# An AdaLN block: the projection stage reordered around a modulation row, and the other modulation rows made inside full attention

### What does this kernel compute?

```python
mod = (_silu(L0_c) @ L0_wmod).reshape(L0_c.shape[0], 6, 1, -1)
sa, ca, ga, sb, cb, gb = (mod[:, 0], mod[:, 1], mod[:, 2], mod[:, 3], mod[:, 4], mod[:, 5])
ga = (2 * (ga >= 0) - 1) * jnp.maximum(jnp.abs(ga), 0.25)
gb = (2 * (gb >= 0) - 1) * jnp.maximum(jnp.abs(gb), 0.25)
h = _layernorm(x, axis=-1) * (1 + ca) + sa
x = x + ga * attention(h)            # q = h @ wq.T, k = h @ wk_a.T @ wk_b.T, v = h @ wv_a.T @ wv_b.T,
                                     # 16 heads of 16, rotary q and k, softmax over all keys, @ wo.T
h = _layernorm(x, axis=-1) * (1 + cb) + sb
x = x + gb * ffn(h)                  # two layers of windowed attention and a gated MLP
return x
```

### What was edited?

In `projections`: scale and shift are made as one row of 512 (silu(c) is the stationary operand, two products), ScalarE copies the row out, and four small transposes turn it into columns. The rotation of wk_b goes from VectorE to GpSimd. VectorE rotates wq before it normalizes the second chunk of x, and TensorE turns that chunk after q of the first chunk instead of before it. The load of `rope` is behind that of the first two modulation blocks, and the loads of the second chunk of x, wo and the rest of `wmod` are issued once those blocks have arrived. In the second chunk k and v come ahead of picking the first chunk's keys, and the banks of the last picks differ. The four other modulation rows leave the projections; their 8 products stand one in each half step from step 52 on in `full_attention`, in a row slot of their own; the guard of the gates is four steps later and copies them out of PSUM first; the multiplication into wo is two steps later and behind a `divide`. The values of the second group of heads are loaded after the first maxima are sent instead of before. The lists of the two layers behind are unchanged.

```diff
+        pRow, row = pQ[0:B, 0, :], hT[0:B, 1, 0, :]
+        spare = vs[0:LAT, 1].rearrange("p t c -> p (t c)")
+        wk, ka, kb = spare[:, 0:D], spare[:, D:D + P].unsqueeze(1), spare[:, D + P:D + 2 * P].unsqueeze(1)
...
+                sp.wait_ge(cols_in, 16)
                 for n in range(1, min(R, NC)):
                     load(n)
+                sp.dma_start(wo_r[:], a["L0_attn_wo"].rearrange("(m p) c -> p m c", p=P)).then_inc(wo_in, 16)
                 wmod_rows = a["L0_wmod"].rearrange("(k p) n -> p k n", p=P)
                 sp.dma_start(w.wmod[:], wmod_rows[:, :, 2 * D:6 * D]).then_inc(fg.rows_in, 16)
...
+                pool.wait_ge(scalar_made, WK_OUT)
+                pool.wait_ge(rope_in, 16)
+                rotate(w.wkb[0:LAT, :].rearrange("p (k i e) -> p k i e", k=1, e=2),
+                       wk.rearrange("p (k i e) -> p k i e", k=1, e=2), rope[0:LAT])
                 for n in range(NC):
                     pool.wait_ge(v_ready.sem, v_ready.upto(n))
...
-                dve.wait_ge(low_in, 16 * 5)
-                link(nc.vector.tensor_scalar(ropeq[:], rope[:], float(HD) ** -0.5, None, ALU.mult))
-                dve.wait_ge(tensor_made, LOW_TURNED)
-                rotate(w.wkb[0:LAT, :].rearrange("p (k i e) -> p k i e", k=1, e=2),
-                       pB[0:LAT].rearrange("p (k i e) -> p k i e", k=1, e=2), rope[0:LAT], 1)
-                stats_of(1, 1, range(EARLY_STEPS))
-                dve.wait_ge(tensor_made, COLS_DONE)
+                dve.wait_ge(tensor_made, COLS_TURNED)
                 cols = pMod.rearrange("p (r k b) -> p r k b", r=2, k=KT)
                 nc.vector.tensor_copy(w.shift[:], cols[:, 0]).then_inc(vector_made, 1)
                 nc.vector.tensor_scalar(w.scale[:], cols[:, 1], 1.0, None, ALU.add).then_inc(vector_made, 1)
-                stats_of(1, 1, range(EARLY_STEPS, LN_INCS))
-                normalize(1, 1)
+                dve.wait_ge(rope_in, 16)
+                link(nc.vector.tensor_scalar(ropeq[:], rope[:], float(HD) ** -0.5, None, ALU.mult))
                 dve.wait_ge(tensor_made, WQ_TURNED)
-                dve.wait_ge(vector_made, KEY_ROT)
                 rotate(w.wq[:].rearrange("p k (i e) -> p k i e", e=2),
                        pK[:, 0, :].rearrange("p (k i e) -> p k i e", k=KT, e=2), ropeq, KT)
+                stats_of(1, 1, range(LN_INCS))
+                normalize(1, 1)
                 for n in range(NC):
...
                     if n == 0:
                         dve.wait_ge(picked.sem, picked.upto(n, 1))
                         nc.vector.tensor_copy(fg.q[:, :, n * CH:(n + 1) * CH], pH[:]).then_inc(stack_out.sem, 1)
-                        keys_out(n, pH)
                     else:
-                        keys_out(n, pQ)
+                        keys_out(n - 1, pH)
+                        keys_out(n, pK)
...
                     if n == 0:
-                        turn_rows(wo_in, wo_r, pQ)
-                    if n + 1 < NC:
-                        turn(n + 1, 1 - p)
+                        turn_rows(wo_in, wo_r, pH)
+                        pe.wait_ge(vector_made, Q_ROT)
                     else:
-                        pe.wait_ge(h_ready.sem, h_ready.upto(n))
                         pick_heads(n - 1, 0, pH)
-                    if n == 0:
-                        pe.wait_ge(vector_made, Q_ROT)
-                        pe.wait_ge(scalar_made, WO_OUT)
                     if n >= 1:
...
-                    if n > 0:
-                        pe.wait_ge(stack_out.sem, stack_out.upto(n - 1, 1))
-                        pick_heads(n - 1, 1, pH)
+                    if n + 1 < NC:
+                        if n == 0:
+                            pe.wait_ge(scalar_made, WO_OUT)
+                        turn(n + 1, 1 - p)
                     pe.wait_ge(lat_ready.sem, lat_ready.upto(n))
+                    if n == 0:
+                        pe.wait_ge(key_made, 1)
                     if n >= 1:
                         pe.wait_ge(lows.sem, lows.upto(n - 1, 2))
                         pe.wait_ge(v_ready.sem, v_ready.upto(n - 1))
...
+                    if n > 0:
+                        pe.wait_ge(stack_out.sem, stack_out.upto(n - 1, 1))
+                        pick_heads(n - 1, 1, pH)
...
-                pe.wait_ge(low_in, 16 * 5)
+                pe.wait_ge(low_in, 16 * 4)
...
-                turn(0, 0)
                 pe.wait_ge(cols_in, 16)
                 pe.wait_ge(vector_made, SILU)
+                for k in range(KT):
+                    last = nc.tensor.matmul(pRow, w.cT[:, k, :], wmod[:, k, :], start=(k == 0), stop=(k == KT - 1))
+                last.then_inc(tensor_made, 1)
+                turn_rows(wq_in, wq_r, pK)
+                pe.wait_ge(scalar_made, ROW_OUT)
                 for i in range(2 * KT):
-                    for k in range(KT):
-                        last = nc.tensor.matmul(pMod[:, i * B:(i + 1) * B], wmod[:, k, i * P:(i + 1) * P],
-                                                w.cT[:, k, :], start=(k == 0), stop=(k == KT - 1))
+                    last = nc.tensor.transpose(pMod[:, i * B:(i + 1) * B], row[:, i * P:(i + 1) * P], ident[0:B, 0:B])
                 last.then_inc(tensor_made, 1)
-                pe.wait_ge(vector_made, KEY_ROT)
-                turn_rows(wq_in, wq_r, pK)
+                turn(0, 0)
                 for n in range(NC):
                     body(n, n % 2)
-                pe.wait_ge(stack_out.sem, stack_out.upto(NC - 2))
-                pick_heads(NC - 1, 0, pH)
-                pick_heads(NC - 1, 1, pQ)
-                pe.wait_ge(fg.rows_in, 16)
-                pe.wait_ge(v_ready.sem, v_ready.upto(NC - 1))
-                for quarter in range(4):
-                    cols = slice(quarter % 2 * D, (quarter % 2 + 1) * D)
-                    for k in range(KT):
-                        last = nc.tensor.matmul(pL[0:B, quarter // 2, cols], w.cT[:, k, :],
-                                                w.wmod[:, k, quarter * D:(quarter + 1) * D],
-                                                start=(k == 0), stop=(k == KT - 1))
-                    last.then_inc(rows_done, 1)
+                pick_heads(NC - 1, 0, pQ)
+                pick_heads(NC - 1, 1, pK)
...
-                    if n == 0:
-                        act.wait_ge(tensor_made, WO_TURNED)
-                        nc.scalar.copy(w.wo[:].rearrange("p k n -> p (k n)"), pQ[:, 0, :]).then_inc(scalar_made, 1)
...
                     nc.scalar.copy(lat[:, p], pL[:, 0, :]).then_inc(lat_ready.sem, 1)
-                    if n + 1 < NC:
-                        h_out(n + 1, 1 - p)
+                    if n == 0:
+                        act.wait_ge(tensor_made, WO_TURNED)
+                        nc.scalar.copy(w.wo[:].rearrange("p k n -> p (k n)"), pH[:, 0, :]).then_inc(scalar_made, 1)
...
                     act.wait_ge(q_done.sem, q_done.upto(n))
                     nc.scalar.copy(parts[:, p, 0, 0], pQ[:]).then_inc(hi_ready.sem, 1)
+                    if n + 1 < NC:
+                        h_out(n + 1, 1 - p)
                     def v_out(bank):
...
-                act.dma_start(rope[:], a["rope"].rearrange("(o t) i -> o t i", o=1).to_broadcast([P, 2, P])
-                              ).then_inc(low_in, 16)
                 act.dma_start(wmod[:], a["L0_wmod"].rearrange("(k p) n -> p k n", p=P)[:, :, 0:2 * D]
                               ).then_inc(cols_in, 16)
-                act.dma_start(wo_r[:], a["L0_attn_wo"].rearrange("(m p) c -> p m c", p=P)).then_inc(wo_in, 16)
+                act.dma_start(rope[:], a["rope"].rearrange("(o t) i -> o t i", o=1).to_broadcast([P, 2, P])
+                              ).then_inc(rope_in, 16)
...
+                nc.scalar.copy(wk, pB[0:LAT]).then_inc(scalar_made, 1)
+                act.wait_ge(tensor_made, ROW_DONE)
+                nc.scalar.copy(row, pRow).then_inc(scalar_made, 1)
                 h_out(0, 0)
                 for n in range(NC):
                     body(n, n % 2)
                 act.wait_ge(picked.sem, picked.upto(NC - 1, 1))
-                nc.scalar.copy(fg.q[:, :, (NC - 1) * CH:], pH[:]).then_inc(stack_out.sem, 1)
-                for bank in range(2):
-                    act.wait_ge(rows_done, 2 * bank + 2)
-                    nc.scalar.copy(fg.mods[:, 2 * bank:2 * bank + 2, :],
-                                   pL[0:B, bank, :].rearrange("p (r c) -> p r c", r=2))
+                nc.scalar.copy(fg.q[:, :, (NC - 1) * CH:], pQ[:]).then_inc(stack_out.sem, 1)
...
-    GUARD_AT = STEPS - LEAD
+    MOD_STEPS = 4 * KT
+    MOD_FROM = STEPS - LEAD
+    GUARD_AT = MOD_FROM + MOD_STEPS // 2
...
+            if t == MOD_FROM:
+                order.append(("mods",))
             if t >= KB and t % KB == 2:
                 order.append(("sum", t // KB - 1))
...
-                    if n >= NB:
-                        sp.wait_ge(v_spread.sem, v_spread.upto(n - NB))
-                    load_values(sp, v_d, Vc[s], b, g, v_in[n].sem)
```

(66 more changed lines are left out.)

### What did one profiled run look like?

How to read it: one execution, slowest core, us unless ns; L and a number is a source line. 1 busy time by engine, 2 the same in 40 slices (tenths; PEclk the granted TensorE clock), 3 DMA queues, 4 the chain that set the end, 5 groups by cost and what they waited for, 6 DMA issues and landing times. The chain is left out here.

```text
span 625.5 us, 11257 instructions; the slowest of 8 cores (618.0 to 625.5 us)
## 1 busy us (share of the span) xinstructions
PE 549.7 (88%) x3934; PEld 353.2 (56%) x3934; DVE 453.3 (72%) x1125; ACT 376.3 (60%) x845; POOL 253.9 (41%) x355
## 2 busy tenths in 40 slices
PE   3896699999999989769999877898989999877997
PEld 3442233333333324547777665686867777655877
DVE  4558989999999921879888975454568889765442
ACT  1340068888888897237787666633466777855532
POOL 1006400620002000026788434466556688624745
PEclk9996579999999999999999999899999999889999
DMA  7093874252012033200002202000032000020011
GB/s 200 31 251 104 124 95 137 42 80 68 3 25 63 2 80 95 69 9 1 6 5 77 68 5 82 5 4 1 2 80 72 6 6 6 5 73 5 5 35 34
DMA packets 31756, 32.21 MB, mean 52 GB/s; under 512 B 11962, under 2 KB 26323, under 8 KB 31700
## 3 DMA queue, kind: packets, MB, share of 16 engines
q1 hardware_dynamic: 30850, 30.45, 20.7%
q10 hardware_dynamic: 850, 1.05, 0.7%
HBM read 22.97 MB, written 7.34 MB: 48 GB/s over the span
## 5 line engine op out<-in xcount | busy, mean ns | idle before, releaser
L1022 ACT ACTIVATE fa_P<-bank 128x512 f32<-128x512 f32 x256 | 139.3, 597 | 61.1 <-PE bank L897 55.0
L1049 DVE TENSOR_REDUCE fa_mx<-bank 128x2 f32<-128x1024 f32 x128 | 154.3, 1223 | 10.5 <-PE bank L867 9.2
L2070 POOL TENSOR_TENSOR la_pn<-la_pr,la_ri 128x512 f32<-128x512 f32 (+1 forms) x64 | 79.7, 1260 | 56.0 <-DVE la_ri L2223 55.9
L914 PE MATMUL bank<-fa_P,fa_V 128*32 128x256 f32 x1024 | 82.9, 396 | 2.8 <-ACT fa_OT L1008 2.2
L1522 PE MATMUL bank<-lw_wqkv,ft_xT 128*128 128x512 f32 x270 | 75.1, 415 | 6.6 <-DVE ft_xT L2250 3.8
L1621 PE MATMUL bank<-la_hT,lw_w 128*128 128x512 f32 x264 | 70.1, 415 | 5.4 <-DVE la_uF L2316 3.1
L1839 ACT ACTIVATE la_pr<-la_sm,la_mn 128x256 f32<-128x256 f32 (+1 forms) x128 | 62.2, 489 | 17.6 <-DVE la_mn L2214 12.4
L2214 DVE CUSTOM_DVE_ANT_0 la_sm<-bank,lw_mask,la_rn 128x256 f32<-128x256 f32 (+1 forms) x128 | 53.8, 463 | 24.6 <-issue 24.5
L1621 PEld LDWEIGHTS bank<-la_hT,lw_w 128*128 128x128 f32 x264 | 50.3, 198 | 18.9 <-DVE la_uF L2316 4.3
L1522 PEld LDWEIGHTS bank<-lw_wqkv,ft_xT 128*128 128x128 f32 x270 | 48.3, 191 | 19.6 <-ACT ft_xT L1802 4.1
L1568 PE MATMUL bank<-ident,la_pn 128*128 128x128 f32 x240 | 39.3, 286 | 14.4 <-ACT la_pT L1849 7.9
(11 more groups left out here) (226 smaller groups left out, 1001.5 us busy)
## 6 DMA issues: line engine op xcount, KB each, us to landing
parts_d<-pj_parts SPq DMA_DIRECT2D x8, 512.0 KB, 7.1
lw_stage<-in_L_ffn_wqkv SPq DMA_DIRECT2D x2, 1536.0 KB, 8.9
lw_stage<-in_L_ffn_w SPq DMA_DIRECT2D x4, 640.0 KB
lw_trig<-in_trig SPq DMA_DIRECT2D x2, 1024.0 KB, 6.9
fa_K<-parts_d SPq DMA_DIRECT2D x12, 128.0 KB, 4.2
fa_Q<-parts_d SPq DMA_DIRECT2D x12, 128.0 KB, 6.9
lw_stage<-in_L_ffn_w SPq DMA_DIRECT2D x2, 682.0 KB
pj_x<-in_L_attn_x SPq DMA_DIRECT2D x2, 512.0 KB, 9.1
```

The source lines that it names most:

```text
L914: last = nc.tensor.matmul(pO[h * 32:(h + 1) * 32, cols], V[:, s, kb, h, :], Pr[:, t % 2, h, cols], start=(kb == 0 and part == 0), stop=(kb ...
L1022: nc.scalar.activation(Pr[:, t % 2, h, :], pS[:, i % T, :], ACT.Exp).then_inc(exped.sem, 1)
L1049: nc.vector.tensor_reduce(mx[:, half, :, a, q, kh], row_slot(("row", j)), AX.X, ALU.max).then_inc(row_free, 1)
L2070: nc.gpsimd.tensor_tensor(pn[:, hp % 2, :, lo:], pr[:, hp % 2, :, lo:], inv, ALU.mult).then_inc(s["weighted"].sem, 1)
```

### How long did it take before?

| | us |
|---|---|
| time, median of 3 runs (range) | 629.66 (628.22 to 629.68) |
| the profiled execution's own time | 627.29 |
| its span on the slowest core (core 4) | 625.5 |
| spans of the 8 cores | 618.0 to 625.5 |
| busy in the span of core 4: PE, VectorE, ScalarE, GpSimd | 549.7, 453.3, 376.3, 253.9 |
| mean granted TensorE clock, die 0 and die 1 | 0.959, 0.953 |

### What was expected?

It took the kernel before full attention as one serial chain, with VectorE's maxima setting the pace at attention's start. Attention 5.0 us earlier plus 1.9 us lost in its last steps gave -3.1 us: 626.5 us, between 623.8 and 630.2 us.

### Faster or slower?

Change in run time: -1.1%.

Against 629.47 us (median of 15 executions) the changed kernel took 622.14 us (median of 15; ratio 0.9889, 95% interval 0.9865 to 0.9913): 1.11% or 7.0 us faster. The ratio leaves out executions that were slowed with TensorE at a lower clock on one die, so it gives 7.0 us where the two medians differ by 7.3 us.

What follows compares the result with a forecast made beforehand.

Steps and rivals of the forecast that it cites:

- Four modulation rows out of the projections: End of the projections: without the four rows' 3.61 us on TensorE, attention begins at about 45.7 us, 2.8 us less.
- Their price inside attention: Last twelve steps of attention: moved products cost 0.45 us each against some 0.2 us slack; eight halves lose 1.9 us.
- The gate in time: Gate reaches wo at about 243 us instead of 232.37 us, just in time for the projection, at 243.6 us with the delay.
- The front of the projections: Serial chain before attention: scale and shift come 1.5 to 2 us forward, and reordered chunks add perhaps 0.5 us.
- the order of the chunks: First and second chunk in the projections: the second chunk's turn leaves the first q's way, adding perhaps 0.5 us.
- the shorter row product and a free VectorE: Scale and shift in the projections: two wide products, turned, with VectorE free, bring this 1.5 to 2 us forward.

### Why was the prediction wrong: no term for TensorE's rate at the front, and another cause of the earlier scale and shift?

The main cause of the 7.0 us (622.14 against 629.47 us, a ratio of 0.9889) is that full attention starts 7.5 us earlier, at 41.1 instead of 48.6 us (median over the cores), while the stretch from there to the layers behind takes only 1.1 us more. The prediction had 5.0 us earlier and 1.9 us more.

- **Four modulation rows out of the projections: 2.8 us expected, right.** With those rows alone put back into the projections of the changed kernel, attention started 2.9 us later (44.1 us). In the changed kernel the last keys are out at 39.02 us and attention begins at 39.46 us on core 4, where 3.1 us lay between them before.
- **Their price inside attention: 1.9 us expected, near what was measured.** Eight half steps went from 1.19 to 1.38 us, 1.5 us in sum; 0.24 us each had been expected, and 0.19 us were measured. Between cores on which TensorE's clock came back at the same point of attention, the changed kernel needs 1.5 to 2.1 us more up to the last products of the stretch. That only 1.1 us are left at its end (220.0 and 221.1 us; with the rows put back 219.8 us) was not foreseen: on five cores those last products took 4.4 instead of 5.9 us. This part of the difference to the forecast is luck with the clock.
- **The gate in time: right, with a delay that was too large.** The row that the output weights are multiplied with was expected about 10 us later and just in time. Counted from the start of attention on core 4 its multiplication came 6.4 us later (190.2 and 183.8 us), and was done 2.75 us before the projection wanted it (230.37 and 233.12 us).
- **The front of the projections: 2.0 to 2.5 us expected (1.5 to 2 us at scale and shift, about 0.5 us from the order of the chunks), 4.8 us measured. This is the step that failed.** The last keys are out at 40.7 us instead of 45.5 us (medians). The forecast had no term for TensorE's rate, which is worth 1.5 to 1.9 us, and it put the gain at scale and shift, 2.3 us, down to the wrong cause. Three things lie in it:
  - *Loads and order of TensorE, only together (first scaled copy 16.8 us instead of 19.2 us).* The prediction credited the shorter row product and a free VectorE. The row product is not shorter (3.50 us on core 0, the columns 3.41 us), and with columns in its place the copy came at the same time (16.9 us). The statistics that VectorE did ahead of scale and shift were read on core 4, where the copy came 2.5 us after the column products; on four of the eight cores it was 0.4 us. With the new order of loads alone (the first two modulation blocks ahead of `rope`, and the second chunk of x, wo and the rest of `wmod` behind their arrival) the kernel before did not move: ratio 1.0004, first scaled copy at 19.1 us. With the changed kernel's order but the old loads the copy came at 19.7 us, again no gain. With the new loads and the modulation ahead of the turn of the first chunk on TensorE and of the statistics of the second on VectorE, in the kernel before, it came at 16.0 us. Each half alone meets the other's wait: the blocks are there but TensorE stands before a turn that waits for VectorE (13.64 us on core 0), or TensorE is free but the blocks are not there (12.42 us on core 0, after 2.26 us of waiting).
  - *TensorE's rate (1.5 to 1.9 us).* The prediction took the first latent product (the first chunk of h times the weights `waT`, which is what the first scaled copy releases) as it was, 3.78 us. In the changed kernel it takes 1.98 us on five of the eight cores. With scale and shift made as columns instead of the row, all else unchanged, it took 3.38 to 3.78 us on seven cores and attention started 1.9 us later. Within the changed kernel itself, the three cores with a slow latent product (3.29 to 3.78 us) need 24.2 to 24.4 us from its start to attention, and the five others 22.7 to 22.8 us. Filling TensorE's idle time in the kernel before brought the product to 1.99 to 3.19 us.
  - *The order of the chunks, the wq rotation ahead of the second chunk among them (0.6 to 0.9 us, expected 0.5 us).* With columns and so the slow latent product, the changed kernel needs 25.7 us from the first scaled copy to the last keys (25.4 us on the die whose clock stayed at 1.00), the kernel before 26.3 us; with the row it needs 23.8 us. The order is also what keeps the gain at the copy: with loads and modulation order alone in the kernel before, the first q still waits for VectorE and comes 8.2 us after the copy, and the last keys 27.7 us after it. How this divides between the rotation of wq, the rotation of wk_b on GpSimd and the order of k, v and picks was not run; nor was the later load of the second group's values.

Undoing only the order of the loads in the changed kernel gave back about 4 us (ratio 0.9952 against 0.9889), more than half of the gain and the most of the three parts that were undone one by one, though the intervals overlap; yet made alone it gives nothing that can be measured (1.0004, 0.9969 to 1.0039). The shares don't add up, because they share their waits.

That the loads matter although ScalarE's queue issued the blocks at 3.1 us, early enough, is seen in their landing: 9.0 to 13.8 us after the issue in the kernel before, beside 1.5 MB that SyncE's queue issued within 1.1 us behind it, and 6.8 to 8.8 us after an issue at 2.5 us in the changed kernel, where those 1.5 MB wait until the blocks have landed. The Trainium skill ("DMA: Bandwidth & Descriptors", Issuing engines are not separate DMA queues) says that DMAs started by different engines run on the same 16 engines and interleave. The landing times agree.

The slow and the fast latent product differ by 3.78 / 1.98 = 1.9, that is the two levels of 1.2 and 2.4 GHz, though the profile's granted clock reads 1.00 in both stretches on core 0. On cores 5 and 7 of the changed kernel it does show the lower level (0.50 from 20 to 22 us). The Trainium skill ("TensorE: Matmul & The Clock Gate", Part 1: The HAM clock gate, with its section Seeing it yourself) knows these two levels and warns that the clock events of a trace have been seen to be unreliable; the durations on core 0 agree with both. A slow product in a trace has to be read from its duration beside the same shape later on, and the prediction didn't do that: in the kernel before the same shape took 1.96 us some 11 us later. Core 0 of the kernel before:

```profile
20.48 3.78 PE L518 MATMUL bank<-pj_hT,waT 128*128 128x512 f32 x4 [0.91 <-ACT pj_hT L600]
...
31.43 1.96 PE L518 MATMUL bank<-pj_hT,waT 128*128 128x512 f32 x4
```

### What carries over to other kernels?

At the start of a kernel, read for each first product both what it waits for and what stands ahead of it in its engine's list: moving a load forward pays only if the engine is ready for it, and a new order pays only if the data is there. Compare the first products of a shape with later ones of the same shape; if they take twice as long, work that brings TensorE to its higher level before the critical chain is worth time that no busy share shows. A wait behind that work can take the level away again: on one core of the kernel before with new loads and the modulation first, the first q then took 6.33 us instead of 3.70 us. Small products moved out of a serial stage into the steps of a busy one cost less than they gave here (1.5 us in the half steps for 2.9 us), but look for the point where their result is wanted.

### What did the runs show of the hardware?

- On core 0 of the changed kernel with columns, sixteen one-column passes keep TensorE busy for 3.57 us without a gap, and the latent product some 4 us behind them takes 3.78 us; on core 0 of the changed kernel, four passes of 512 columns keep it busy for 3.50 us, and the same product behind them takes 1.98 us.
- It is not certain for a core: with the same program, cores 3, 5 and 7 of the changed kernel had 3.78, 3.66 and 3.29 us. They are not alike. On core 3 the turn of x ahead of it was slow too (1.97 us). On cores 5 and 7 that turn ran at the higher rate (1.09 us); then TensorE waited 1.54 us for ScalarE's copy, as on every core, and the granted clock was 0.50 from 20 to 22 us. Core 5, a line of its timeline and one of its busy times between 19 and 22 us (the last three numbers are granted clock, DMA share and GB/s):

```profile
15.98 1.09 PE L506 MATMUL bank<-ident,pj_xn 128*128 128x128 f32 x8
...
19.00:22.00 3.00, 3.00 (x4) 0.91 (x3) 2.78 (x15) 0.00 (x0) 0.00 (x0) 0.50 0.28 115
```

- In two of the eight profiled executions TensorE's granted clock fell on one die alone late in the projections: 0.81 to 0.82 on all four cores of die 0 between 37 and 40 us, and 1.00 on die 1. One was the kernel before with twenty extra identity products per core, where the q product of the second chunk took 3.98 to 4.37 us instead of 3.60 us on three of the four cores; the other was the changed kernel with columns, which has no extra products. So these runs do not show that extra TensorE work caused it. The Trainium skill ("TensorE: Matmul & The Clock Gate", Seeing it yourself) tells of a limit that takes a whole die to 13/16 of the clock when three of its cores run dense products; a granted clock of 0.81 on one die and not on the other agrees.
